# Attention block on one core: the product with V ahead of the turn on TensorE, and the sum with x ahead of the maximum on VectorE

**Profile.** The page is one execution under the profiler, slowest core; times in us unless marked ns, Lnnn a source line. Parts: engine busy times, 40 slices in busy tenths (PEclk is TensorE's granted clock), DMA queues, the critical chain, the costliest instruction groups (busy, mean ns, idle before and its releaser), DMA issues.

```text
span 128.5 us, 3152 instructions
## 1 busy us (share of the span) xinstructions
PE 115.6 (90%) x1185; PEld 81.9 (64%) x1185; DVE 95.9 (75%) x246; ACT 89.0 (69%) x122; POOL 83.3 (65%) x59
## 2 busy tenths in 40 slices
PE   0599996988998999999989999999899999998971
PEld 0373554555764677667656886676568876777960
DVE  3669789999756967998578677775877777777823
ACT  1304419999798687887776878878868788788300
POOL 6000003969999988899768897999665756876000
PEclk9999999999999999999999999999999999999998
DMA  3692000898998999999999999999999999999922
GB/s 97 168 351 120 0 3 0 150 105 159 189 183 162 192 185 123 252 191 187 112 260 188 191 141 239 185 134 176 231 186 134 207 230 140 196 209 206 82 87 82
DMA packets 67502, 20.65 MB, mean 161 GB/s; under 512 B 65184, under 2 KB 65952, under 8 KB 67488
## 3 DMA queue, kind: packets, MB, share of 16 engines
q1 hardware_dynamic: 66720, 20.19, 87.0%
q10 hardware_dynamic: 704, 0.26, 0.8%
q0 software_dynamic: 64, 0.00, 0.0%
HBM read 2.36 MB, written 2.10 MB: 35 GB/s over the span
## 4 chain that ended last, share of the span: by engine, by line
POOL 52%; issue 20%; PE 10%; DMA 7%; ACT 4%; DVE 2%; POOLq 2%; ACTq 0%; SPq 0%
POOL p_hl L299 41%; POOL z_lo L292 5%; DMA ptT<-p_hl 4%; POOL z L279 3%; DMA wqkv_sb<-in_L_conv_w_qkv_dram 3%; PE scores L731 2%; ACT probs L358 2%; POOL z_hi L286 2%; POOLq L44 2%; ACT p_hl L365 2%; POOL rstd L271 1%; DVE row_max L455 1%; PE o_ps L690 1%; PE misc L640 1%; PE scores L710 1%
## 5 line engine op out<-in xcount | busy, mean ns | idle before, releaser
L299 POOL TENSOR_TENSOR p_hl<-probs,p_hl 128x1024 f16<-128x1024 f32 x31 | 65.9, 2130 | 26.4 <-ACT p_hl L365 26.1
L455 DVE TENSOR_REDUCE row_max<-scores 128x1 f32<-128x1024 f32 x32 | 39.1, 1221 | 19.3 <-PE scores L666 19.1
L358 ACT ACTIVATE probs<-scores,exp_bias,esc 128x1024 f32<-128x1024 f32 x32 | 38.5, 1203 | 18.8 <-DVE exp_bias L458 18.8
L365 ACT ACTIVATE p_hl<-probs 128x1024 f16<-128x1024 f32 x32 | 33.8, 1057 | 1.0
L682 PE MATMUL o_ps<-v_hi,ptT 128*128 128x128 f16 x256 | 32.0, 219 | 0.9 <-DMA ptT<-p_hl 0.5
L683 PE MATMUL o_ps<-v_lo,ptT 128*128 128x128 f16 x256 | 32.0, 219 | 0.0
L682 PEld LDWEIGHTS o_ps<-v_hi,ptT 128*128 128x128 f16 x256 | 25.0, 98 | 3.0 <-issue 0.8
L664 PE MATMUL scores<-z_hi,t_hi 128*128 128x512 f16 x64 | 24.3, 380 | 2.4 <-DVE t_lo L444 1.3
L683 PEld LDWEIGHTS o_ps<-v_lo,ptT 128*128 128x128 f16 x256 | 25.0, 98 | 0.2
L666 PE MATMUL scores<-z_hi,t_lo 128*128 128x512 f16 x64 | 24.3, 379 | 0.0
L665 PE MATMUL scores<-z_lo,t_hi 128*128 128x512 f16 x64 | 24.3, 379 | 0.0
(11 more groups left out here) (118 smaller groups left out, 138.6 us busy)
## 6 DMA issues: line engine op xcount, KB each, us to landing
out_dram<-out_sb SPq DMA_DIRECT2D x7, 256.0 KB, 3.6
x_sb<-in_x_dram SPq DMA_DIRECT2D x3, 512.0 KB, 4.5
ptT<-p_hl SPq DMA_TRANSPOSE x61, 3.4
x_sb<-in_x_dram SPq DMA_DIRECT2D x2, 256.0 KB, 3.3
out_dram<-out_sb SPq DMA_DIRECT2D x1, 192.0 KB, 2.0
wqkv_sb<-in_L_conv_w_qkv_dram ACTq DMA_DIRECT2D x1, 128.0 KB, 4.0
wqkv_sb<-in_L_conv_w_qkv_dram ACTq DMA_DIRECT2D x1, 64.0 KB, 3.7
wp_sb<-in_L_conv_w_proj_dram ACTq DMA_DIRECT2D x1, 64.0 KB, 3.8
```

Of the source, the lines that this page charges most:

```text
L299: nc.gpsimd.tensor_tensor(p_hl[:, g % RING, 1], probs[:, g % RING], p_hl[:, g % RING, 0], ALU.subtract).then_inc(plo_ready, 1)
L358: nc.scalar.activation(probs[:, g % RING], scores[:, g % SLOTS], ACT.Exp, bias=exp_bias[:, g:g + 1], scale=esc[:], accum_out=row_sum[:, g: ...
L365: nc.scalar.activation(p_hl[:, g % RING, 0], probs[:, g % RING], ACT.Copy).then_inc(phi_ready, 1)
L455: nc.vector.tensor_reduce(row_max[:, g:g + 1], scores[:, g % SLOTS], AX_X, ALU.max).then_inc(max_ready, 1)
```

**Starting point.**

| | before |
|---|---|
| time, median of 3 | 129.63 us (129.54 to 129.87) |
| the profiled execution: its time, its span | 130.25 us, 128.5 us |
| PE busy | 115.6 us (90%) |
| DVE busy | 95.9 us (75%) |
| ACT busy | 89.0 us (69%) |
| GpSimd busy | 83.3 us (65%) |
| DMA transposes and stores, queue q1 | 87.0% of 16 engines |
| granted TensorE clock, mean | 0.996 |

**Reference program.**

```python
def reference(x, gamma, beta, w_qkv, b_qkv, w_proj, b_proj):   # x: 4 x 128 x 32 x 32, so N = 1024
    h = group_norm(x, groups=32, eps=1e-6) * gamma + beta        # per image, over 4 channels and all N
    qkv = einsum('oc,bcn->bon', w_qkv, h) + b_qkv
    q, k, v = three parts of qkv, each transposed to b x N x 128
    attn = softmax(einsum('bqc,bkc->bqk', q, k) / sqrt(128))
    out = einsum('bqk,bkc->bqc', attn, v)
    out = einsum('oc,bcn->bon', w_proj, transposed out) + b_proj
    return x + out
```

**Patch.** In every step g, PE makes the product with V of tile g-4 before it turns tile g-5. DVE adds x to tile g-6, not g-5, and does so between the scaling of tile g-5 and the maximum of tile g; the sum of tile 26 moves to behind the loop. SyncE issues the store of four finished tiles one step later.

```diff
@@ SyncE, behind the transposes of step g
-                done = g - LAG - CT
+                done = g - LAG - CT - 1
                 if done >= 0 and done % CT == 0:
                     store(done, CT)
@@ DVE, step g
                 done = g - LAG - 1
                 if done >= 0:
                     scale_output(done)
+                if done >= 1:
+                    add_input(done - 1)
                 maxima(g)
-                if done >= 0:
-                    add_input(done)
                 if g >= 1:
                     inverse_sum(g - 1)
@@ DVE, behind the loop
             scale_output(LAST - 4)
+            add_input(LAST - 5)
             dve.wait_ge(hi_turned, 1)
@@ PE, step g
                 score_tile(g)
-                if g > LAG:
-                    turn(g - LAG - 1)
                 if g >= LAG:
                     if g == LAG:
                         pe.wait_ge(vareps_ready, 2)
                     values(g - LAG)
+                if g > LAG:
+                    turn(g - LAG - 1)
                 if s in (1, 2):
```

**Effect.** Change in run time: -0.55%.

| | before | after |
|---|---|---|
| time, median of 20 runs each | 129.62 us (129.22 to 130.57) | 129.05 us (128.46 to 129.87) |
| ratio to before, 95% interval | | 0.9945 [0.9924, 0.9966] |
| the profiled execution: its time, its span | 130.25 us, 128.5 us | 129.16 us, 127.3 us |

The change makes the kernel 0.55% faster. The prediction had 130.1 us and slower as the likelier side. A ratio leaves out the runs that lie over 1.5% above the fastest of their kernel, so one can differ from the ratio of the medians.

The account below looks back on a forecast made before the run. The prediction took PE to bound the loop, 9 tenths busy through most of it. Its terms, -0.5 + 0.8 + 0.2, made +0.5 us on 129.63, so 130.1 us, range 128.6 to 131.3.

Parts of the forecast that it names:

- slower as the likelier side: For the whole kernel's time: slower was given a chance of 0.45, same 0.30, faster 0.25.
- DVE's work is only rotated, so PE's wait moves from the turn to the product: In the loop: x's sum returns behind the scaling, so the product with V waits for its bank, nearly as long.
- The product waits for the tile two earlier, in every step: At the product with V: it reuses the bank of two tiles earlier and waits for that tile's sum with x.
- 0.5 us back in nine steps: On PE in the loop: starting the product directly gives back up to 0.1 us in nine steps, about 0.5 us.
- 0.8 us for the turn's weight load behind short products: On PE: the turn's fp32 weight load is less hidden, 0.02 to 0.04 us in 27 steps, about 0.8 us lost.
- 0.2 us for the later store: At the end: the store of tiles 20 to 23 goes just ahead of the last full transpose, about 0.2 us more.
- The way to the other side: In the loop: x's sum fits DVE's idle time, nine waits vanish, some 3 us, giving 126.8 us; faster had 0.25.

**Why the prediction missed the direction.**

The prediction was 130.1 us, slower, with 0.5 us lost; measured were 129.05 us beside 129.62. The two pieces that made up the gain in the loop, 0.79 and 0.42 us, stand nowhere in its sum.

**The main cause.** DVE's sum with x moved from behind the row maximum to ahead of it. In the last step of each of the first three images, t_low for the next image stands behind the maximum, and the next image's first scores wait for it. Without the sum between them t_low started 1.46 us behind the maximum, not 1.71, and these three steps fell from 4.02 to 3.75 us, 0.79 us together. Swapping just t_low and the sum, with all else as before, gave a ratio of 0.9933 [0.9909, 0.9956]; an extra operation as long as the sum, put ahead of t_low in the full change, brought the steps back to 4.02 us and the ratio to 1.0002 [0.9984, 1.0019].

**DVE's work is only rotated, so PE's wait moves from the turn to the product.** The premise of the rotation was right and its use too narrow: it was followed to one reader alone. It holds for whatever waits on the far end of the rotated stretch, the scaling and the sum. In seven steps the product with V waited where the turn had waited, 4.10 us in all in place of 4.01, and six of these steps kept their time within 0.01 us (3.75 to 3.74 us, and 3.02 to 3.01 us; the seventh fell by 0.05). It fails for what lies inside the stretch: t_low comes earlier by the sum's 0.26 us. This is the step of the forecast that failed: the 0.79 us of these three steps stand in no term of its sum. The row that would have shown it stood in the list of waits of the kernel before, next to the turn's: the scores' loads lost 4.0 us to t_lo in four waits, only 1.4 us less than the turn's.

```profile
PEld scores L664 <- DVE t_lo L444: 4.0, 4, 1.2
```

**The product waits for the tile two earlier, in every step.** In step 5 there is no such tile, so the product with V found its bank free and left the turn's wait behind: the step fell from 3.33 to 2.74 us, step 6 rose by 0.17. This is the second term that the sum lacked, 0.42 us. With PE's new order in this one step alone the loop was 0.45 us shorter and the ratio 0.9939 [0.9918, 0.9960]. A first pass through a pipeline was left out of the forecast.

**0.5 us back in nine steps, as the product starts directly rather than behind the turn.** Of the nine waits counted on, one lies in step 5 and one behind the loop; in the seven steps that are left nothing came back. In step 28 the product did start earlier against the scores, 0.48 us behind their last product where it had been 0.60, but the turn then took its slot on PE behind it. With DVE's new order and PE's old one, the turn ran inside the wait for the bank, and six steps were 0.12 us shorter than in the full change; that kernel had a ratio of 0.9894 [0.9866, 0.9922]. So in these steps PE's half of the change costs 0.12 us each.

**0.8 us for the turn's weight load behind short products.** Oversized: it needed 0.02 to 0.04 us in each of 27 steps, and the shortest steps went from 2.74 or 2.75 to 2.75 us, at most 0.01 us each. Steps 5, 6, 7, 15 and 23 left aside, the loop took 65.42 us before and 65.43 us after.

**0.2 us for the later store, as it delays the last transpose.** Neither shown nor ruled out. The store moved alone gave 1.0018 [0.9995, 1.0042], and the last transpose then landed in 4.30 us, less than the 4.75 us in the kernel before. But in the three other kernels with the later store it landed in 4.72 to 4.82 us, and in the three others with the store in its old place in 4.34 to 4.48 us.

**The way to the other side, 3 us by nine vanished waits**, did not happen as told: the bank was not free. It is real when DVE's part is left out. With PE's new order alone, three steps fell by 0.34 us, two by 0.21, one by 0.53, and the loop by 2.12 us in the trace of the fastest run. How much of it the time keeps is not settled: the six runs scattered from 127.20 to 131.23 us, with a median of 129.20 beside 129.83. The two halves of the change get in each other's way: DVE's half puts the bank's release last, and PE's half needs it first. DVE's half alone gave 0.9894 [0.9866, 0.9922], both together 0.9945 [0.9924, 0.9966]; for PE's half alone the steps of its trace say the same, but its time doesn't show it.

The Trainium skill, "PSUM — Partial Sum Buffer", section "PSUM bank collisions raise a hardware error", says to guard PSUM with semaphores by bank and quadrant, not by address. The kernel does so: the product with V writes columns 0 to 127 of a bank and waits for a sum that reads columns 128 to 255 of it, and the trace shows that wait (the product's weights load at 105.34, 0.07 us behind the end of the sum). That a collision would follow without the wait, no run here shows.

**What stays open.** The loop of the full change was 1.20 us shorter in the traces, the medians differ by only 0.57 us. The profiled execution of the kernel before took 130.25 us, 0.63 above its median; its last transpose landed in 4.75 us, where three other kernels with the store in the same place gave 4.34 to 4.48. If some 4.4 us is the usual landing there, the 4.77 us of the full change took about 0.4 us back at the end (an estimate from these landings). It would also fit the kernel with the extra operation, whose loop was 0.47 us shorter at an unchanged time and whose last transpose landed in 4.82 us. The later store is then the suspect, but moved alone it did not do this (4.30 us), so the cause is open. Nor do the parts add up: t_low moved alone gave 0.9933, the new order in step 5 alone 0.9939, and the full change, which has both, 0.9945. Single traces also differ ahead of the loop's changed part: from the start to tile 5's maximum, where the order of all engines is the same in all eight kernels, they took 29.86 to 30.63 us.

**What to carry to other kernels.**

When an operation moves within an engine's loop, list every operation between its old and its new place and ask who waits for each: those at the ends may stand still while one inside comes earlier by the whole length. Put a short operation that nobody is waiting for where another engine waits anyway, as the turn under the wait for the bank (0.12 us a step), and not behind the long work. When two reorderings on two engines meet at one semaphore, price each alone and both together; the pair can be worth less than one of them.

**What was not expected of the hardware.**

The turn's fp32 weight load (0.14 us) behind products that start every 0.055 us stretched a step by at most 0.01 us; next to nothing was exposed. And the closing transpose, 4.30 to 4.82 us from issue to landing in eight traces of nearly the same end of the kernel, moves the span by up to half a microsecond, as much as the change did; what sets it was not found.
